# One program for both halves of the tokens: the seam between half 0 and half 1 of a Mamba-2 style mixer

### What does this kernel compute?

```python
x = L0_attn_hidden_states                     # (4, 512, 1024)
xn = _layernorm(x, axis=-1)
s = _L0_attn_ref(xn, ...)
g = _silu(_L0_ffn_ref(xn, ...))
x = x + s * g

# inside _L0_attn_ref
proj = jnp.einsum('bld,pd->blp', hidden_states, in_proj_w)
conv = conv_bias
for k in range(K):
    conv = conv + pad[:, k:k + L, :] * conv_weight[:, k]
xBC = jax.nn.silu(conv)
...
y = jnp.moveaxis(ys, 0, 1) + x * D[None, None, :, None]
var = jnp.mean(yg * yg, axis=-1, keepdims=True)
yn = (yg * lax.rsqrt(var + EPS)).reshape(B, L, I) * norm_weight
yn = yn * jax.nn.silu(gate)
out = jnp.einsum('bli,di->bld', yn, out_proj_w)
```

### What was edited?

Both halves run inside one `mixer_block`. The group number g now runs from 0 to 15 in the waits, and `at` (0 to 7) picks the weights. There is no wait for the stores, barrier or clearing of semaphores between the halves; waits on single counters stand in their place. In group 7 of half 0 the tiles 0 to 4 of x of half 1 are loaded (slots 8, 8, 12, 15, 19) into the parts of xbc that are free by then, and tiles 0 to 3 get their statistics (slots 10, 11, 14, 17) and are normalised (slots 11, 12, 15, 18). Tile 5 is loaded when the last y of half 0 is done, tiles 6 and 7 when tiles 0 and 1 are transposed. In `front` of half 1 each engine takes the tiles and the drained slots of half 0 in turn. The transposes go through three PSUM banks instead of four, in both halves; the second product of B and C in group 0 of each half is a slot later (11 for 10).

```diff
-FIRST = Plan(cb=[9, 10], load=[9, 10, 12, 14, 15, 17, 19, 20], ...
+FIRST = Plan(cb=[9, 11], load=[9, 10, 12, 14, 15, 17, 19, 20], ...
+STAGES = CONV_TILES
+STAGE = [XT, XT + 1] + list(range(XT)) + [XT, XT + 1]
+AHEAD_LOAD = [8, 8, 12, 15, 19]
+AHEAD_STATS = [10, 11, 14, 17]
+AHEAD_SCALE = [11, 12, 15, 18]
...
+        def x_free(eng, half, t):
+            if t >= STAGES:
+                eng.wait_ge(early_of[half].turned, 2 * (t - STAGES) + 2)
+            elif half:
+                if STAGE[t] < XT:
+                    eng.wait_ge(y_done, UNITS * (half * GROUPS - 1) + SEQS * STAGE[t] + SEQS)
+                else:
+                    eng.wait_ge(cb_done, SEQS * half * GROUPS)
...
 # sync engine
-            if half + 1 < HALVES:
-                sp.wait_ge(y_done, UNITS * GROUPS)
-                prefetch_x(sp, d, mix, half + 1, x_ahead)
-                sp.wait_ge(x_ahead, 16 * XT)
-            for q in range(SEQS):
-                sp.wait_ge(stored[q], 16 * GROUPS)
+                    if plan is LAST and half + 1 < HALVES:
+                        for t in due(AHEAD_LOAD, s):
+                            load_x(half + 1, t)
...
+                else:
+                    load_small(half)
+                    for t in range(STAGES, NT):
+                        load_x(half, t)
+                    load_x(half, STAGES - 1)
+                    drain(piece, half - 1)
+                    load_branch_w(half)
...
 # scalar engine, front
+                    if t == 0 and half:
+                        act.wait_ge(proj_done, SLOTS * half * GROUPS)
+                        act.wait_ge(e.small_loaded, 16)
+                        act.activation(small_hi, small_raw, ACT.Copy).then_inc(e.small_step, 1)
+                    high(half, 2 * t)
+                    high(half, 2 * t + 1)
+                    if half:
+                        drain(piece, half - 1, SLOTS + t, SLOTS + t + 1)
...
 # vector engine, early work of half 1, slot 1
+                    need(dve, scaled, SEQS * half * GROUPS)
 # vector engine, front and last group
+                    if t >= ahead:
+                        stats_of(half, t)
                     if t:
-                        low(2 * t - 2)
-                        low(2 * t - 1)
+                        low(half, 2 * t - 2)
+                        low(half, 2 * t - 1)
+                    if t >= ahead:
+                        normalise(half, t)
+                    if half:
+                        drain(last_piece, half - 1, SLOTS + t, SLOTS + t + 1)
...
+                    if plan is LAST and half + 1 < HALVES:
+                        for t in due(AHEAD_STATS, s):
+                            stats_of(half + 1, t)
+                        for t in due(AHEAD_SCALE, s):
+                            normalise(half + 1, t)
...
 # tensor engine, front
                 for n in range(2 * NT):
                     t, h = divmod(n, 2)
-                    pe.wait_ge(xn_done, t + 1)
-                    need(pe, lo_done, n - 3)
+                    pe.wait_ge(e.xn_done, t + 1)
+                    need(pe, e.lo_done, n - 2)
...
                     mm.then_inc(e.turned, 1)
+                    if half and h:
+                        drain(piece, half - 1, SLOTS + t, SLOTS + t + 1)
                     if n % 4 == 1 and n > 4:
                         small_products(n // 4 - 1)
                     if n in FILL:
-                        project(0, 0, FILL[n])
-                project(0, 0, FILL[2 * NT])
+                        project(g, 0, FILL[n])
+                project(g, 0, FILL[2 * NT])
                 small_products(NT // 2 - 1)
...
-            for half in range(HALVES):
-                mixer_block(nc, core, mix, half)
-                core.end_phase()
+            mixer_block(nc, core, mix)
+            core.end_phase()
```

More of the change, by code:

```diff
@@ L236, in mixer_block @@
         sm_sum = rstd_b[:, 0, 272:272 + NT * 2].rearrange("p (t w) -> p t w", w=2)
[L238 to L251, removed]
+        early_of = [Early(lambda name, half=half: sem(f"{name}_{half}")) for half in range(HALVES)]
+        rows_loaded = sem("rows_loaded")
         w_loaded = [sem("w_loaded0"), sem("w_loaded1")]
@@ L272, in mixer_block, with groups, ends_all, after @@
         ADDS = UNITS - SEQS
[L274 to L290, removed]
+        def groups(eng, step, half):
+            base = half * GROUPS
+            step(base, 0, half, FIRST, None)
+            step(base + 1, 1, half, LATER, FIRST)
+            with eng.Fori(base + 2, base + GROUPS - 1) as g:
+                step(g, g - base if base else g, half, LATER, LATER)
+            step(base + GROUPS - 1, GROUPS - 1, half, LAST, LATER)
+        def ends_all(half, plan):
+            return plan is LAST and half == HALVES - 1
+        def after(at, plan):
+            return 0 if plan is LAST else at + 1
+        def open_groups(g, s, half, plan, before):
+            return ([(g - 1, before, half, s + SLOTS)] if before else []) + [(g, plan, half, s)]
+        def drain(piece, half, begin=SLOTS, end=DRAIN):
+            for s in range(begin, end):
+                piece(half * GROUPS + GROUPS - 1, LAST, half, s)
+        def x_free(eng, half, t):
[6 more added lines that the diff above has]
+                    eng.wait_ge(cb_done, SEQS * half * GROUPS)
         def toks(q, k):
@@ L340, in piece, with load_x, load_small, load_branch_w @@
                     sp.wait_ge(scaled, SEQS * g + q + 1)
-                    sp.dma_start(d["y"][half, bass.ds(g * XT, XT), :, q * SEQ:(q + 1) * SEQ].rearrange("k p i -> p k i"),
+                    sp.dma_start(d["y"][half, bass.ds((g - half * GROUPS if half else g) * XT, XT), :, q * SEQ:(q + 1) * SEQ].rearrange("k p i -> p k i"),
                                  gate[:, :, q * SEQ:(q + 1) * SEQ]).then_inc(stored[q], 16)
-            def step(g, plan, before, last):
+            def load_x(half, t):
+                x_free(sp, half, t)
+                sp.dma_start(xbc[:, STAGE[t], :], d["x"][half * NT + t]).then_inc(early_of[half].x_loaded[STAGE[t]], 16)
+            def load_small(half):
+                need(sp, multiplied, UNITS * (half * GROUPS - 1) + UNITS - 2)
+                sp.dma_start(small_raw, d["w_small"]).then_inc(early_of[half].small_loaded, 16)
+            def load_branch_w(half):
+                need(sp, added, ADDS * half * GROUPS)
+                sp.dma_start(w_branch, d["w_branch"]).then_inc(early_of[half].branch_w_loaded, 16)
+            def step(g, at, half, plan, before):
                 for s in range(SLOTS):
                     if plan is FIRST and s < NT:
-                        load_bx(s)
+                        load_bx(half, s)
                     if s % 2 == 0:
@@ L350, in step @@
                         if ahead < TILES:
[L351 to L354, removed]
+                            load_w(g, at, ahead)
+                        elif not ends_all(half, plan):
+                            load_w(g + 1, after(at, plan), ahead - TILES)
+                    for group in open_groups(g, s, half, plan, before):
@@ L355, in step @@
                         piece(*group)
[L357 to L370, removed]
@@ new lines, in _ @@
+            for half in range(HALVES):
+                front(half)
+                groups(sp, step, half)
+            drain(piece, HALVES - 1)
+            for q in range(SEQS):
+                sp.wait_ge(stored[q], 16 * HALVES * GROUPS)
+                sp.wait_ge(rstd_stored[q], 16 * HALVES * GROUPS)
+            for half in range(HALVES):
+                for i in range(2):
+                    sp.wait_ge(early_of[half].branch_stored[i], 16 * NT // 2)
+                sp.wait_ge(early_of[half].cum_stored, 16)
@@ new lines, in front @@
+            def front(half):
+                ahead = len(AHEAD_STATS) if half else 0
+                for t in range(NT):
+                    if t >= ahead:
+                        ln_rstd(half, t)
+                    if t == 1:
+                        small_low(half)
+                    if half and SLOTS + t < min(LAST.scale):
+                        drain(piece, half - 1, SLOTS + t, SLOTS + t + 1)
+                rms_scale(half)
+                if half:
+                    drain(piece, half - 1, min(LAST.scale))
@@ L481, in mix_streams @@
                 pool.tensor_tensor(bx[t % 2][:, 0:2 * CW], bx[t % 2][:, 0:2 * CW], bx[t % 2][:, 2 * CW:],
-                                   ALU.add).then_inc(mix_step, 1)
-                pool.wait_ge(mix_step, 3 * t + 2)
-                pool.tensor_tensor(mixed[t % 2], bx[t % 2][:, 0:CW], bx[t % 2][:, CW:2 * CW], ALU.add).then_inc(mix_step, 1)
-            def step(g, plan, before, last):
+                                   ALU.add).then_inc(e.mix_step, 1)
+                pool.wait_ge(e.mix_step, 3 * t + 2)
@@ L487, in step @@
+                pool.tensor_tensor(mixed[t % 2], bx[t % 2][:, 0:CW], bx[t % 2][:, CW:2 * CW], ALU.add).then_inc(e.mix_step, 1)
```

(199 more changed lines are left out.)

403 lines of the change are left out of this document (204 added, 199 removed).

### What does the profiler show before the change?

One profiled execution on the slowest core, in us unless ns is written; L12 is line 12 of the kernel. 1 busy time (PEld: TensorE's weight loads), 2 busy tenths in 40 slices (PEclk: granted clock), 3 DMA queues, 4 the chain that ended last, 5 costly groups with the idle time before them and its releaser, 6 DMA issues. The chain is left out here.

```text
span 3163.2 us, 44961 instructions
## 1 busy us (share of the span) xinstructions
PE 3019.7 (95%) x14304; PEld 2349.2 (74%) x14304; DVE 2166.0 (68%) x2660; ACT 1745.6 (55%) x3716; POOL 643.5 (20%) x447
## 2 busy tenths in 40 slices
PE   7999999999999995999999999999995999999998
PEld 6777777777777764777777777777773888888776
DVE  7667667676767664767666766767573887668877
ACT  3566575756657571475665757575673223233433
POOL 3212212121221213412222221221223000001112
PEclk9999999999999996999999999999997999999999
DMA  3434343343434333433353433334342444456555
GB/s 129 140 144 154 106 153 103 136 154 108 151 112 157 114 110 123 139 135 134 107 173 102 154 122 140 125 116 154 104 159 95 140 148 139 149 180 223 207 210 176
DMA packets 125815, 444.90 MB, mean 141 GB/s; under 512 B 17776, under 2 KB 22000, under 8 KB 109296
## 3 DMA queue, kind: packets, MB, share of 16 engines
q1 hardware_dynamic: 117840, 423.18, 39.8%
q0 software_dynamic: 4096, 14.68, 1.2%
q10 hardware_dynamic: 3744, 5.51, 0.5%
HBM read 397.90 MB, written 45.42 MB: 140 GB/s over the span
## 5 line engine op out<-in xcount | busy, mean ns | idle before, releaser
L939 PE MATMUL bank<-x_hi,w_hi 128*128 128x512 f32 x2560 | 1024.3, 400 | 7.3 <-DVE acc L696 7.3
L941 PE MATMUL bank<-x_hi,w_lo 128*128 128x512 f32 x2560 | 999.3, 390 | 0.0
L940 PE MATMUL bank<-x_lo,w_hi 128*128 128x512 f32 x2560 | 997.3, 390 | 0.0
L696 DVE SCALAR_TENSOR_TENSOR acc<-bank,conv_w,acc 128x511 f32<-128x511 f32 (+2 forms) x576 | 430.7, 748 | 321.3 <-ACT acc L523 294.0
L939 PEld LDWEIGHTS bank<-x_hi,w_hi 128*128 128x128 f32 x2560 | 481.0, 188 | 125.9 <-issue 22.4
L941 PEld LDWEIGHTS bank<-x_hi,w_lo 128*128 128x128 f32 x2560 | 480.7, 188 | 104.2
L940 PEld LDWEIGHTS bank<-x_lo,w_hi 128*128 128x128 f32 x2560 | 481.6, 188 | 93.5
L523 ACT ACTIVATE acc<-bank,tap_par 128x512 f32<-128x512 f32 x192 | 149.3, 778 | 583.7 <-PE bank L941 432.7
L1444 PE MATMUL bank<-wo_hi,y_hi 128*128 128x512 f32 x1024 | 401.4, 392 | 40.4 <-DVE wo_lo L1311 36.5
L1445 PE MATMUL bank<-wo_lo,y_hi 128*128 128x512 f32 x1024 | 399.9, 391 | 0.0
L1446 PE MATMUL bank<-wo_hi,y_lo 128*128 128x512 f32 x1024 | 399.7, 390 | 0.0
(11 more groups left out here) (153 smaller groups left out, 3395.6 us busy)
## 6 DMA issues: line engine op xcount, KB each, us to landing
attn<-cum_scratch SPq DMA_DIRECT2D x128, 1280.0 KB, 6.7
w_raw<-in_w_in SPq DMA_DIRECT2D x160, 512.0 KB, 3.7
y_raw<-y_scratch SPq DMA_DIRECT2D x128, 512.0 KB, 3.7
y_scratch<-gate SPq DMA_DIRECT2D x32, 1024.0 KB, 6.5
wo_raw<-in_w_out SPq DMA_DIRECT2D x128, 256.0 KB, 3.8
xbc<-in_x SPq DMA_DIRECT2D x16, 512.0 KB, 4.9
attn<-in_x SPq DMA_DIRECT2D x16, 512.0 KB, 3.7
rstd_b<-rc_scratch SPq DMA_DIRECT2D x32, 256.0 KB, 3.9
```

What stands on the lines that cost most here:

```text
L696: dve.scalar_tensor_tensor(acc[:, s % 2, back:], bank_proj[s % 2][:, 0:SEQ - back], mix.conv_w[:, g, m, 3 - back:4 - back], acc[:, s % 2, ...
L939: pe.matmul(out, w_hi[m % 2][:, k, :], hi, start=(k == 0), stop=False)
L940: pe.matmul(out, w_hi[m % 2][:, k, :], lo, start=False, stop=False)
L941: mm = pe.matmul(out, w_lo[m % 2][:, k, :], hi, start=False, stop=(k == KT - 1))
```

### How long did it take before?

| quantity | value |
|---|---|
| median of 3 runs | 3162.28 us |
| profiled execution | 3164.7 us, its span 3163.2 us |
| TensorE busy | 3019.7 us, 95% of the span |
| VectorE / ScalarE / GpSimd busy | 2166.0 / 1745.6 / 643.5 us |
| last slot of half 0 begins on TensorE | 1171.66 us |
| second slot of half 1 begins on TensorE | 1260.58 us |
| `weigh` of the last unit of half 0 (L734, VectorE) | 1181.63 us, for 2.82 us |
| load of a tile of x into xbc, issue to landing | 4.9 us (median of 16) |
| one matmul of the projection, 128x512 | 390 to 400 ns in the records |

### What was predicted before the run?

The prediction took TensorE (95% busy) as the bound and its gap between the halves as the gain: 47 us less there, 3 us taken off, so 3162.3 - 44 = 3118 us, range 3106 to 3134.

### What happened to the run time?

Change in run time: -1.8%.

The changed kernel takes 3103.05 us (median of 4 runs, 3101.23 to 3104.78), the kernel before, run beside it, 3161.05 us (3157.76 to 3163.45). The ratio is 0.9817, with a 95% interval of 0.98 to 0.9834: 58 us less.

The account below looks back on a forecast made before the run.

Parts of the forecast that it names:

- the first one: Whole kernel: TensorE, 95% busy, sets the pace, so the change is worth what it takes out of TensorE's 83.5 us gap.
- The 3 us that were taken off: Deduction for VectorE waiting in slot 1 for GpSimd's scaling, less slack in group 0, and four tiles' statistics in group 7.
- The sum for the seam: Between the halves: the second slot of half 1 begins at 1213 us against 1260.58, 47 us less.
- The last y of half 0: End of half 0: done at 1192 us, against 1189.84 before, as VectorE and TensorE alternate transposes and drained pieces.
- the load of tile 5: Front of half 1: starts only after half 0's last y, takes 4.9 us to 1197; statistics and normalising follow to 1200.
- The normalising of tile 7: Front of half 1: tiles 6 and 7 follow tile 5 at VectorE's step of about 3.6 us a tile, to 1207 us.
- Statistics ahead: Group 7 of half 0: four tiles' statistics, some 9 us of VectorE, fit its gate slots and leave the chain.
- The tail: Between the halves: the change removes the wait for the scaling and stores that end half 0; no separate size given.
- Three banks for four: Transposes: one PSUM bank fewer costs nothing, as VectorE's order already sets that step.
- The strongest way to the other side: Front and first eight slots of half 1: circular waits keep TensorE's clock at 0.50, 5.5 us extra a slot, about 3172 us.

### Why was the prediction wrong?

**The main cause of the outcome** is the seam between the halves, as was forecast: with the barrier, the wait for the stores and the late loads gone, and four tiles of x prepared beside the gate slots of group 7, the way from the last slot of half 0 to the second slot of half 1 fell from 88.92 to 44.69 us, by 44.2 of the 60.8 us between the two profiled executions (58 us by the medians). In the kernel before TensorE stood still there for 30.19 us, for the loads of x stood in the sync engine's queue behind the tail's stores, and these behind GpSimd's scaling; in the changed kernel its longest wait in this stretch is 2.16 us. The step that failed is the first one: that the change is worth what it takes out of TensorE's gap between the halves. The other 16.6 us came from outside that gap.

**What it left out.** It said that VectorE would wait in slot 1 for GpSimd's scaling and that group 0's early chain would start with less slack, and took off 3 us for that. The change also moves the second product of B and C of group 0 from slot 10 to slot 11, in both halves; the prediction gave this no term, neither a cost nor a gain. In the kernel before TensorE waited 4.60 us for it in each half, for it stands behind VectorE's mask of the first product, and that behind the convolution of the tile that TensorE has just projected; the granted clock was 0.65 in the 8 us behind the wait in half 0 and 0.79 in half 1. Moving that one number in the kernel before alone gave 3147.83 against 3163.59 us, 15.8 us less; moving it back in the changed kernel brought both waits back and 3120.38 us. So a term of about 16 us was missing. The 3 us that were taken off did not come: to the last slot of half 0 the changed kernel took 1161.67 us and from the second slot of half 1 on 1896.04 us, the kernel before with only that number moved 1162.21 and 1895.6.

**The sum for the seam** was 47 us less, and 44.2 was measured. That the forecast as a whole was 44 us less is luck: 47 was 3 us too much, and 3 us were taken off for what did not come. That the seam would shrink so far held; what would set its end did not. The last y of half 0 was put 20 us behind the start of the last slot and came 18.7 us behind it. From there the forecast let everything hang on the load of tile 5. That step was wrong in kind: the load was issued at 1180.4 and took 3.6 us, so it was there at about 1184.0, and VectorE only came to it at 1188.77. Timeline of VectorE in the changed kernel:

```profile
1179.64 0.75 DVE L846 SCALAR_TENSOR_TENSOR y<-xbc,d_ch,bank 128x512 f32<-128x512 f32 x1 [2.53 <-PE bank L1088]
...
1186.61 1.29 DVE L877 TENSOR_TENSOR x_lo<-bank,x_hi 128x512 fp32r<-128x512 f32 x2 [1.92 <-ACT x_hi L666]
1187.97 0.81 DVE L896 TENSOR_SCALAR xbc<-xbc,mv,rstd 128x1024 f32<-128x1024 f32 x1
...
1188.77 1.28 DVE L887 BATCH_NORM_STATS2 rows<-xbc 128x6 f32<-128x512 f32 x2
...
1198.74 0.81 DVE L896 TENSOR_SCALAR xbc<-xbc,mv,rstd 128x1024 f32<-128x1024 f32 x1
```

And of TensorE:

```profile
1182.42 0.33 PE L1124 MATMUL bank<-x_hi,w_hi 128*88 128x256 f32 x1
...
1185.28 1.04 PE L1137 MATMUL bank<-ident,xbc 128*128 128x128 f32 x8
```

What held VectorE back was the order of the engines: the low parts of tile 3 (L877), for which it waited 1.92 us, and the normalising of tile 4 (L896) stood ahead of tile 5's statistics (L887). The low parts were late because TensorE worked from 1182.42 to 1185.28 us on the small projection (L1124) before it transposed tile 3 (L1137). The normalising of tile 7 ended 37.9 us behind the start of the last slot, where 35 had been forecast, and the second slot of half 1 began at 44.7, where 41.3 had been.

**Statistics ahead.** It counted them as some 9 us of VectorE taken off the chain. Without them, the rest of the change in place, the kernel took 3128.23 us for 3103.05, and the seam was 20.4 us longer: they were under-sized, because in an interleaved order a tile that is not ready holds up the last units of half 0 behind it as well.

**The tail.** That the tail's scaling and stores come off the chain was right. With the tail of half 0 worked off before the tiles of half 1 are taken up, still without any barrier, the kernel took 3132.50 us: TensorE waited 19.3 us for one subtraction of 1.67 us on GpSimd that stood behind the scaling, and the seam was 71.66 us; with the scaling alone put back behind that work, the kernel took 3114.16 us and the seam 50.57 us. The seam of the kernel before with only the second product moved was 89.74 us, so the 18.1 us between that and 71.66 are what the barrier, the wait for the stores, the late loads and the statistics ahead cost or gave together in that order; the barrier was not tried by itself. In the trace of the kernel before 2 us at most lie between the last load's landing and the engines' leaving the barrier; what the wait for the stores and the late loads cost one by one stays open.

**Three banks for four** in the transposes: forecast as free. TensorE's waits for x in the front of half 0 are 16.2 us in five times both before and after, so there it held. In the seam it is open: TensorE waited twice 0.96 us (at 1176.66 and 1181.14) for VectorE to have taken the low part out of a bank, waits that a fourth bank would not have had by the program's conditions, and the kernel was not tried with four.

**The strongest way to the other side**, a thinly used TensorE at half its clock through the front, did not happen in the changed kernel: it fell to 0.78 in the 8 us behind the last slot and was 1.00 from 1175 us on. Without the statistics ahead it was near: 0.74 over 39 us.

### What carries over to other kernels?

Read every line of a change against the trace, the small ones too: one number in a plan was worth 16 us, more than a quarter of the gain, and its wait stood in the list of waits of TensorE, put down to "issue". A product that needs another engine's work on the slot just finished closes a circle, here through TensorE, ScalarE and VectorE; one slot later it was free. Where two stages are run into each other on engines that keep their order, ask of each engine, and of the queue of loads and stores, what its next instruction waits for: a long wait (here a scaling behind a round trip through memory) must stand behind all short work that others need, and a tile may only be put between the last units if it is ready.

### What did the runs show of the hardware?

VectorE's instructions took longer beside GpSimd's scaling. Timeline of VectorE in the changed kernel:

```profile
1202.43 3.62 DVE L928 COPY mean<-mv 128x8 f32<-128x8 f32 x1
1208.14 3.57 DVE L768 TENSOR_TENSOR w_lo<-w_raw,w_hi 128x1024 fp32r<-128x1024 f32 x1 [2.08 <-ACT w_hi L578]
```

And GpSimd beside it:

```profile
1201.39 9.24 POOL L472 TENSOR_TENSOR gate<-gate,rstd_b 128x2048 f32<-128x2048 f32 x2
```

The row of GpSimd is two scalings of 4.6 us; the first ended at 1206.0, the second at 1210.6. The copy of eight numbers a lane took 3.62 us and ended at 1206.05, with the first; the w_lo subtraction took 3.57 us and ended at 1211.7, 1.1 us behind the second. With the scaling done earlier, where the tail was worked off first, they took 0.16 and 1.23 us. In the two other kernels that scale behind the front (without statistics ahead; tail first, scaling last) the copy took 3.63 us and the subtraction 3.57 again, and the copy ended within 0.1 us of the first scaling's end. The Trainium skill, SBUF — State Buffer, section "SBUF: two separate sides", says that VectorE and GpSimd share one pair of ports by an exclusive lock held for the whole instruction, and that a VectorE instruction with two SBUF inputs needs it against a GpSimd instruction that reads SBUF. The w_lo subtraction is one and the scaling reads `gate` from SBUF, and the trace agrees: 1.23 us of work from the second scaling's end would end at 1211.9, and it ended at 1211.7. It cost TensorE little: the convolution behind the subtraction came late, and TensorE waited 1.44 us for it at 1214.09, its longest wait from there to 1300 us.

TensorE's granted clock fell after short waits too: behind 4.60 us of idle time it was 0.65 over the next 8 us (0.79 in half 1), so that wait was paid for once as idle time and again as slow matmuls: the kernel before with the product a slot later came to its last slot of half 0 9.5 us earlier. Not every wait did this: behind 2.29 us of idle time at 25.05 us, in the kernel before, the clock stayed at 1.00 from 24 to 28 us and eight transposes took 1.09 us, where they take 1.97 us at 0.50.
